# Rows of attention maxima moved into q by small DMAs instead of matmuls and a copy

## The edit

The "row" pieces go. Each chunk's four columns of `mx16` are written to row 64 of `q_b` by four DMAs of 128 elements, started by SyncE when the chunk's maxima are ready. In the switch layers these are woven into SyncE's other transfers; in the causal layer SyncE has nothing else. The scores wait for the DMAs' semaphores `row0` to `row3`, and VectorE waits for the last head's DMAs of a chunk before it writes that chunk's `mx16` again. A head has four pieces fewer (72 instead of 76, and 50 instead of 54 in the causal layer), and its last piece is now the last maximum matmul.

```diff
--- before.py
+++ after.py
@@ -131,7 +131,7 @@
         SIGNALS = (
             "loaded", "causal_loaded", "consts", "turned", "weights_kept",
             "ln_stat", "ln_std", "ln_rstd", "ln_x", "ln_turned", "ln_kept",
-            "w_ready", "work_ready", "cast_done", "work_free", "work_copied", "folded", "mx_reduced", "mx_joined", "mx_ready",
+            "w_ready", "work_ready", "cast_done", "work_free", "work_copied", "folded", "mx_reduced", "mx_joined", "mx_ready", "row0", "row1", "row2", "row3",
             "consts_set", "scores_ready", "exp_done", "lo_done", "pv_done", "o_copied", "o_summed", "o_done",
             "v_packed", "gate_ready", "gate_kept", "top_step", "gate_tanh", "pv_split", "mix_split",
             "pv_stored0", "pv_stored1", "mix_stored0", "mix_stored1", "pv_loaded0", "pv_loaded1", "bd_loaded0", "bd_loaded1",
@@ -496,7 +496,7 @@
                     dve.tensor_tensor(v_st[:, u % 2, g:g + 8, 1, :], psum[:, 4 + m % 2, :].rearrange("p (g d) -> p g d", d=D),
                                       v_st[:, u % 2, g:g + 8, 0, :], ALU.subtract).then_inc(sem["vals_split"], 1)
 
-            def moves(sp):
+            def moves(sp, load_row):
                 stores = {"pv": [0, 0], "mix": [0, 0]}
 
                 def store_experts(u):
@@ -562,6 +562,8 @@
                 store_values(4)
                 load(7)
                 store_values(5)
+                for c in range(NCH - 1):
+                    load_row(sp, 0, c)
                 store_values(6)
                 store_values(7)
 
@@ -589,19 +591,15 @@
             for c in range(NCH):
                 for qb in range(QB * c, QB * (c + 1)):
                     pieces += [("max", qb, kc) for kc in range(-(-span[qb // 2] // QC))]
-                if c >= 1:
-                    pieces.append(("row", c - 1, 0))
-            pieces.append(("row", NCH - 1, 0))
             NP = len(pieces)
             assert NP % 2 == 0 and ST % 2 == 0 and ST % PB == 0
             casts = [p for p, q in enumerate(pieces) if q[0] in "qkv"]
             NCAST = len(casts)
 
 
-            by_act = [p for p, q in enumerate(pieces) if q[0] == "row" or (q[0] == "max" and q[2] < DIRECT_FROM)]
+            by_act = [p for p, q in enumerate(pieces) if q[0] == "max" and q[2] < DIRECT_FROM]
             by_dve = [p for p, q in enumerate(pieces) if q[0] in "qkv" or (q[0] == "max" and q[2] >= DIRECT_FROM)]
             NA, ND = len(by_act), len(by_dve)
-            row_at = {c: by_act.index(pieces.index(("row", c, 0))) for c in range(NCH)}
             max_ends = {max(p for p, q in enumerate(pieces) if q[0] == "max" and q[1] // 2 == gr): gr for gr in range(NG)}
             max_end_of = {gr: p for p, gr in max_ends.items()}
 
@@ -660,6 +658,20 @@
 
             with nc.Block() as block:
 
+                def load_row(sp, n, c):
+                    sp.wait_ge(sem["mx_ready"], past["mx_ready"] + n * NCH + c + 1)
+                    for b in range(QB):
+                        t = QB * c + b
+                        sp.dma_start(q_b[D:D + 1, n % 2, t * P:(t + 1) * P], mx16[:, t:t + 1],
+                                     allow_slow_non_contiguous=True).then_inc(sem[f"row{c}"], 16)
+
+                if not switch:
+                    @block.sync
+                    def _(sp):
+                        for n in range(H):
+                            for c in range(NCH):
+                                load_row(sp, n, c)
+
                 if switch:
                     @block.sync
                     def _(sp):
@@ -675,12 +687,13 @@
                             for k in range(GT):
                                 sp.dma_start(dst[k::GT, :, k * E:(k + 1) * E], src[k]).then_inc(signal, 16)
 
-                        moves(sp)
+                        moves(sp, load_row)
                         for s in range(2):
                             sp.wait_ge(sem[f"v_stored{s}"], past[f"v_stored{s}"] + 16 * UNITS // 2)
                         load_values(0)
                         load_values(1)
                         for n in range(H):
+                            load_row(sp, n, NCH - 1)
                             if 1 <= n < H - 1:
                                 sp.wait_ge(sem["pv_done"], past["pv_done"] + PV_CREDIT + n * ST)
                                 load_values(n + 1)
@@ -692,6 +705,8 @@
                                 sp.wait_ge(sem["mask_zero"], past["mask_zero"] + 2)
                                 load_mask(3, bd_mask3, sem["mask3_loaded"])
                             for c in range(NCH):
+                                if c < NCH - 1 and n + 1 < H:
+                                    load_row(sp, n + 1, c)
                                 sp.wait_ge(sem["o_split"], past["o_split"] + n * NCH + c + 1)
                                 sp.dma_start(o_dram[n, c * QC:(c + 1) * QC, :].rearrange("(t p) d -> p t d", p=P),
                                              o_hl[:, c % 2]).then_inc(o_stored[c % 2], 16)
@@ -741,7 +756,7 @@
                             for t in range(8):
                                 mm = pe.matmul(bank[:, t * D:(t + 1) * D], xn_t[:, (8 * i + t) * P:(8 * i + t + 1) * P],
                                                w_now[:, slot, 2 * P:2 * P + D], start=True, stop=True)
-                        elif kind == "max":
+                        else:
 
                             used = max(by_dve.index(pieces.index(("q", i // QB, 0))), by_dve.index(pieces.index(("k", kc, 0))))
                             pe.wait_ge(sem["work_free"], past["work_free"] + n * ND + used + 1)
@@ -752,18 +767,13 @@
                             if diag:
                                 m = P * (2 - i % 2)
                                 mm = pe.matmul(bank[:, w - m:w], big_ident[:, :], mask_q[:, 0:m], start=False, stop=True)
-                        else:
-                            pe.wait_ge(sem["mx_ready"], past["mx_ready"] + n * NCH + i + 1)
-                            for b in range(QB):
-                                mm = pe.matmul(bank[D:D + 1, b * P:(b + 1) * P], mx16[:, QB * i + b:QB * i + b + 1], ident16[:, :],
-                                               start=True, stop=True)
                         mm.then_inc(sem["work_ready"], 1)
 
                     def scores(n, slot, i, kk):
 
                         c, tiles = steps[i]
                         if kk == 0 and (i == 0 or steps[i - 1][0] != c):
-                            pe.wait_ge(sem["work_copied"], past["work_copied"] + n * NA + row_at[c] + 1)
+                            pe.wait_ge(sem[f"row{c}"], past[f"row{c}"] + n * 16 * QB + 16 * QB)
                         if kk == 0 and not (first(n) and i < 2):
                             pe.wait_ge(sem["exp_done"], past["exp_done"] + n * ST + i - 1)
                         kt, b = tiles[kk]
@@ -870,9 +880,7 @@
                             return
                         bank = work[p % 2]
                         act.wait_ge(sem["work_ready"], past["work_ready"] + n * NP + p + 1)
-                        if kind == "row":
-                            act.activation(q_b[D:D + 1, slot, i * QC:(i + 1) * QC], bank[D:D + 1, :], ACT.Copy).then_inc(sem["work_copied"], 1)
-                        elif kind == "max":
+                        if kind == "max":
                             gr, w = i // 2, width(pieces[p])
                             if i % 2 == 0 and kc == 0 and not (first(n) and gr < 2):
                                 act.wait_ge(sem["mx_reduced"], past["mx_reduced"] + n * NG + gr - 1)
@@ -1032,6 +1040,8 @@
                                                          ALU.mult, ALU.max).then_inc(sem["mx_joined"], 1)
                                 dve.wait_ge(sem["mx_joined"], k + 2)
                                 src, unit = mx_dir, 1.0
+                            if not first(n):
+                                dve.wait_ge(sem[f"row{c}"], past[f"row{c}"] + n * 16 * QB)
                             dve.tensor_scalar(mx16[:, tiles], src[:, tiles], unit,
                                               P_HEADROOM / SCORE_SCALE / MAX_UNIT, ALU.mult, ALU.subtract).then_inc(sem["mx_ready"], 1)
 
@@ -1150,6 +1160,8 @@
                                 ("o_copied", OC_CREDIT + H * NCH), ("o_summed", 2 * H * NCH), ("o_done", OD_CREDIT + H * NCH),
                                 ("v_packed", H * (not switch))):
                 past[name] += total
+            for c in range(NCH):
+                past[f"row{c}"] += 16 * QB * H
             if switch:
                 for name, total in (("gate_ready", 2 * NT), ("gate_kept", 2 * NT), ("gate_tanh", GATE_PARTS), ("top_step", 1 + GATE_PARTS * TOPS),
                                     ("pv_split", NT), ("mix_split", 4), ("bd_zero", 1), ("mask_zero", 2), ("vals_ready", BANKS), ("vals_hi", BANKS),
```

## The computation

```
x = x + 0.5 * _L0_ffn_ref(_layernorm(x), ...)    # switch: softmax(q k^T * scale) v, 16 heads
x = x + _L0_attn_ref(_layernorm(x), ...)         # causal: the same with a mask
x = x + 0.5 * _L0_ffn_ref(_layernorm(x), ...)    # switch
x = x + 0.5 * _L1_ffn_ref(...); x = x + _L1_attn_ref(...); x = x + 0.5 * _L1_ffn_ref(...)
```

## Where the time went without the edit

| what | value |
|---|---|
| time, median of 3 runs | 4562.87 us (4562.35 to 4563.44) |
| profiled execution | 4566.42 us, span 4564.7 us |
| TensorE busy (matmul) | 4017.1 us, 88% |
| VectorE busy | 3625.6 us, 79% |
| ScalarE busy | 3383.2 us, 74% |
| DMA packets | 460418, 125.90 MB |
| mean granted TensorE clock | 0.944 of full speed |

### Its profile

How to read it: one execution, slowest core, us unless ns; L and a number is a source line. 1 busy time by engine, 2 the same in 40 slices (tenths; PEclk the granted TensorE clock), 3 DMA queues, 4 the chain that set the end, 5 groups by cost and what they waited for, 6 DMA issues and landing times. The chain is left out here.

```text
span 4564.7 us, 98619 instructions
## 1 busy us (share of the span) xinstructions
PE 4017.1 (88%) x34827; PEld 2587.9 (57%) x34827; DVE 3625.6 (79%) x5130; ACT 3383.2 (74%) x5614; POOL 69.3 (2%) x47
## 2 busy tenths in 40 slices
PE   4479999999999979999999984599999999999787
PEld 2256666666666656555555662365665665666655
DVE  6768898888888848777777847598888888988655
ACT  4368888888989748777777844498988988988322
POOL 0000000000000000000000000000000000000011
PEclk8689999999999989999999997699999999999888
DMA  3622111111111100000000004511211111111200
GB/s 87 141 62 26 20 21 22 18 21 22 18 21 22 21 19 1 2 2 2 2 2 2 1 33 112 110 20 20 23 20 18 22 20 18 23 19 21 58 1 10
DMA packets 460418, 125.90 MB, mean 28 GB/s; under 512 B 414064, under 2 KB 450032, under 8 KB 459904
## 3 DMA queue, kind: packets, MB, share of 16 engines
q1 hardware_dynamic: 459904, 118.95, 15.1%
HBM read 64.39 MB, written 54.53 MB: 26 GB/s over the span
## 5 line engine op out<-in xcount | busy, mean ns | idle before, releaser
L1043 DVE TENSOR_TENSOR prob<-prob 128x1024 f16<-128x1024 f32 (+2 forms) x1472 | 1724.3, 1215 | 123.2 <-ACT prob L895 94.8
L879 ACT ACTIVATE fold<-psum 128x512 f16<-128x512 f32 (+1 forms) x2688 | 1502.3, 599 | 64.1 <-PE psum L750 19.0
L797 PE MATMUL psum<-vpack,prob 128*128 128x129 f16 x10368 | 1443.0, 221 | 36.9 <-DVE prob L1043 18.0
L799 PE MATMUL psum<-vpack,prob 128*128 128x129 f16 x10368 | 1437.8, 220 | 0.0
L895 ACT ACTIVATE prob<-psum 128x1024 f32<-128x1024 f32 x1216 | 1245.7, 1028 | 50.3 <-PE psum L774 48.4
L797 PEld LDWEIGHTS psum<-vpack,prob 128*128 128x128 bf16 x10368 | 1011.7, 98 | 291.8 <-DVE prob L1043 63.8
L799 PEld LDWEIGHTS psum<-vpack,prob 128*128 128x128 f16 x10368 | 1017.0, 98 | 263.7 <-issue 44.0
L750 PE MATMUL psum<-qkv 128*128 128x512 f16 (+1 forms) x2688 | 1013.9, 379 | 54.7 <-ACT fold L879 23.4
L773 PE MATMUL psum<-qkv 128*128 128x512 f16 (+3 forms) x2688 | 1006.3, 374 | 54.1 <-issue 36.7
L774 PE MATMUL psum<-qkv 65*128 65x512 f16 (+3 forms) x2688 | 1010.6, 376 | 0.0
L1011 DVE TENSOR_TENSOR fold<-fold 128x2048 f16<-128x2048 f16 (+3 forms) x1040 | 764.4, 735 | 73.9 <-ACT fold L879 50.9
(11 more groups left out here) (188 smaller groups left out, 2744.8 us busy)
## 6 DMA issues: line engine op xcount, KB each, us to landing
pv_dram<-arena SPq DMA_DIRECT2D x32, 512.0 KB, 4.1
v_dram<-arena SPq DMA_DIRECT2D x16, 1024.0 KB, 6.6
vpack<-v_dram SPq DMA_DIRECT2D x32, 512.0 KB, 6.9
o_dram<-o_now SPq DMA_DIRECT2D x128, 128.0 KB, 1.9
arena<-o_dram SPq DMA_DIRECT2D x128, 128.0 KB
mix_dram<-shared SPq DMA_DIRECT2D x8, 256.0 KB, 2.3
shared<-mix_dram SPq DMA_DIRECT2D x128, 16.0 KB, 2.8
qkv<-in_L_ffn_TW SPq DMA_DIRECT2D x8, 256.0 KB, 3.8
```

The source lines that it names most:

```text
L797: pe.matmul(o_ps[:, b, 0:2 * D + 1], p_hi(i)[:, cols], v, start=kt == 0 and b % 2 == 0, stop=False, skip_group_check=True)
L799: mm = pe.matmul(o_ps[:, b, 0:2 * D + 1], p_lo(i)[:, cols], v, start=False, stop=end, skip_group_check=True)
L879: act.activation(fold[:, gr % 2, i % 2, kc * QC:kc * QC + w], bank[:, 0:w], ACT.Copy, scale=1.0 / MAX_UNIT).then_inc(sem["work_copied"], 1)
L1043: ins = dve.tensor_tensor(p_lo(i)[:, lo:up], prob[:, i % PB, lo:up], p_hi(i)[:, lo:up], ALU.subtract)
```

## A guess before measuring

No single engine was taken to bound a switch layer; TensorE leads in the causal layer. Gains of 30 us (later switch heads) and 30 (later causal heads), less 10 (heads 0), make 50 us: 4513 us, range 4465 to 4565.

## Timing with the edit

New time over old: 0.9959, so close to no change.

The changed kernel takes 4544.24 us (median of 6 runs, 4538.9 to 4548.23) against 4562.61 us before (6 runs): ratio 0.9959, 95% interval 0.9948 to 0.9969. It is 18.4 us faster. The forecast was 4513 us with 4465 to 4565; the direction and the range held, but the gain is little more than a third of the 50 us forecast.

What follows compares the result with a forecast made beforehand.

Steps and rivals of the forecast that it cites:

- The wait for the first row of head 0: Head 0 of the two switch layers: first row queues behind stores of expert values, costing an estimated 5 us each, 10 in all.
- 1 us per later switch head, 30 us in all: Later switch heads (30): 1 us gained of the 2.3 us that ScalarE is freed of per head, 30 us.
- 2 us per later causal head, 30 us in all: Later causal heads (15): 2 us each gained from TensorE's stall and matmuls, 30 us.
- The 32.8 us of TensorE's stall: Attention layers: TensorE stood 32.8 us waiting for the maxima themselves.
- 218 ns: Removed one-column matmuls, 768 in all: 218 ns for four in a row, 42 us of TensorE.
- Rows are ready many steps before their scores, so the landing is hidden: Row DMAs in all attention heads: landing costs nothing, except in head 0 of the two switch layers.
- The slower end, by the last maximum matmul slipping to the last step: Head ends: folds fall among next head's projections, 2 us for 45 heads, less half the gain, about 4625 us; slower 0.15.

## Afterwards

### Why the prediction was wrong

**Outright: what set the outcome.** The change gained 45 us in the causal layer and 9 us in the later heads of the switch layers, and it lost 36 us at the start of the two switch layers, where SyncE reached the DMAs of the first row too late. With the change in the causal layer alone the kernel took 4516.8 us against 4561.5 before; with the whole change and only the first row of head 0 issued earlier it took 4508.1 us against 4544.2 of the change.

- **The wait for the first row of head 0, which the prediction put behind stores of expert values, at 5 us a layer and 10 in all.** This is the step that failed most; the place was right and the size was not. TensorE waited 39.9 and 38.2 us there, and issuing the row earlier gave 36.1 us back, 18 us a layer. The 5 us named no row; in the kernel before, the stores of expert values landed after 4.1 and 6.6 us in the median, so it is about the size of one landing. Half of the wait came earlier: for 19 us after TensorE was ready, SyncE was still issuing what stands ahead of the row in its program, mostly the loads of the last two units, the last one's nine alone 12.4 us. The other half, 20.7 us from first issue to first score, is issue and landing: the row's four DMAs landed after 8.4, 7.4, 12.5 and 15.1 us, and after 6.0 to 8.1 us when they were issued early. How much of that is due to the loads ahead of them, and how much to the eight DMAs of the next two rows right behind, wasn't separated.
- **1 us per later switch head, 30 us in all.** This term missed by 21 us: the gain was 8.5 us in the profiles (13.9 less 5.4), and 8.7 us by the two runs above (4516.8 less 4508.1). The first switch layer gave 13.9 us for 15 heads, close to the forecast; the second lost 5.4 us. Heads 1 to 14 run in a loop of two, which jumps back six times. Heads 1 and 14, whose stretches hold no jump, gained 1.3 to 1.5 us each in both layers (head 1 of the first took 82.9 us before and 81.6 after). The waits at the jump grew, for which the prediction has no term, and head 15 became 1.6 us longer in each layer, which stays unexplained.
- **2 us per later causal head, 30 us in all.** Too small: 42.1 us for 15 heads, 2.8 us each, and 44.7 us for the layer in all. TensorE leads there, and in this layer's later heads its weight loads for the rows had waited 14.1 us for the maxima, and ScalarE 20.9 us for the rows' matmuls, beside 64 copies of 587 ns in the layer. How the 42 us divide among these was not separated. Two rows were misread. The 32.8 us of TensorE's stall that the prediction named count a wait of the weight load and of its matmul, 14.1 and 18.7 us, which in part are the same wait. And 218 ns is the mean record of one one-column matmul: in a 400 us stretch of a switch layer 18 groups of four were busy 6.9 us, 383 ns a group, which makes 74 us of TensorE for 192 groups and not 42.
- **Rows are ready many steps before their scores, so the landing is hidden.** It held for every later head: TensorE waited for a row DMA just twice.
- **The slower end, by the last maximum matmul slipping to the last step.** It did not come. With the matmul put back among the others the kernel took 4603.9 us, 59.6 us more: ScalarE then idled 3.2 us before the last copy-out of head 0 and not 0.8, so the last step seems to have room for that work.

The sum as it should have stood: 45 in the causal layer, 9 in the later switch heads, less 36 at the two starts, 18 us. (As differences of the medians of four kernels these add up by construction; the profiles, read by themselves, give 47.6, 8.5 and 37.8, and 4.2 us elsewhere.) That the change came out faster at all, as forecast, is in part luck: 26 us were missing at the starts and 21 in the later switch heads, and the causal layer's surplus of 15 us made up for some of it.

The growth at the jump back of the loop is seen in the waits. About eight heads of the first switch layer (us, times, longest), before:

```profile
PE psum L773 <- issue: 10.4, 4, 2.8
ACT o_sb L907 <- issue: 10.1, 4, 2.9
```

and after:

```profile
ACT o_sb L915 <- issue: 17.7, 4, 4.8
...
PE psum L783 <- issue: 11.6, 4, 4.4
```

The second switch layer, before:

```profile
ACT o_sb L907 <- issue: 11.0, 4, 2.9
...
PE psum L773 <- issue: 10.8, 4, 2.8
```

and after:

```profile
ACT o_sb L915 <- issue: 16.9, 4, 4.6
...
PE psum L754 <- issue: 11.6, 4, 3.1
PE psum L783 <- issue: 11.0, 4, 3.9
```

Four times in eight heads, once each time round the loop, ScalarE waits 4.2 us instead of 2.75 (4.4 instead of 2.5 in the first layer) for nothing that these rows name. In the second layer alone TensorE has another such wait of 2.9 us at the first projection; over heads 1 to 15 it comes six times and makes 17.0 us, nearly all of the 19.3 us by which the second layer's later heads did worse than the first's. The Trainium skill, "Runtime: NRT & Kernel Launch", section "Instruction fetch mechanics", says that a taken branch whose target is outside the current window forces a fetch by DMA before execution goes on. The trace agrees as far as it goes: in every one of these waits of the changed kernel, six of ScalarE in each layer and TensorE's further six, a 16 KB transfer of the queue that the trace names "q8 instruction" starts, in the wait or at most 0.5 us ahead of it, where over the layer one starts every 12 us. In heads 1 to 15 the second layer has 107 of these transfers and the first 101, six fewer for six jumps; before, both had 108. Why the second layer needs one more each time, and whether another length or place of the loop would save it, no run here shows.

### What to carry to other kernels

When small DMAs replace work on a compute engine, look first at the issuing engine's own program order at the point of first use: here a row whose data was ready at 113 us and whose reader was ready at 218 us came at 258, half of the delay because its DMAs stood behind other issues in SyncE's program. Price each phase of a kernel by itself, the start, the loop and its edge, since one change can gain in one and lose in another; then apply it only where it gains, or move the one issue that comes late. And where the last steps of a round leave an engine idle, a piece of its work may be worth keeping there.

### What the runs showed of the hardware

- A row DMA moves 256 bytes, yet SyncE spent 468 to 4075 ns on one issue (median 601) and it landed after 4.8 us in the median, against 2.0 us for the 128 KB stores of `o_dram`. The count of packets under 512 bytes rose from 414,064 to 524,656, by 110,592 for 768 such DMAs, 144 each: 128 elements and 16 more. The Trainium skill, "DMA: Bandwidth & Descriptors", section "Rules for kernel authors", says that a non-contiguous last dim lowers to one descriptor per element; the trace agrees as far as 128 of the 144 packets go.
- With the rows of the switch layers written twice, the 512 KB loads of values landed after 19.3 us in the median, against 7.2 us with the rows written once. From head 1 of a switch layer on, TensorE waited for none of these loads.
- One stall of 10.49 us of TensorE without a releaser came up in the run with doubled rows, and that kernel's times spread over 23 us where those of the other three variants and of the change spread over 6 to 12. Its cause stays open.
